# The first tile table lists 24 tiles in place of 16, and the pad rows are filled between row loads

**Profiler page.** One profiled execution on the slowest core, in us unless ns is written; L12 is line 12 of the kernel. 1 busy time (PEld: TensorE's weight loads), 2 busy tenths in 40 slices (PEclk: granted clock), 3 DMA queues, 4 the chain that ended last, 5 costly groups with the idle time before them and its releaser, 6 DMA issues. The chain is left out here.

```text
span 745.7 us, 19443 instructions
## 1 busy us (share of the span) xinstructions
PE 685.4 (92%) x5481; PEld 601.3 (81%) x5481; DVE 530.7 (71%) x1834; ACT 491.6 (66%) x1733; POOL 337.5 (45%) x361
## 2 busy tenths in 40 slices
PE   3999799999999899999999999999788899999854
PEld 3986699999995688888888888888578899999743
DVE  6588566666665777787878787877868577777653
ACT  5776566666664478887777778777645566666643
POOL 4200644444433654446666666352645344544500
PEclk9999899999999999999999999999979999999978
DMA  9940344544442211111111111010335434433299
GB/s 308 307 135 1 109 144 142 146 132 128 130 118 83 88 33 40 30 29 59 58 59 58 64 60 66 15 58 5 106 92 168 133 121 128 124 124 127 72 328 347
DMA packets 57864, 83.41 MB, mean 112 GB/s; under 512 B 9520, under 2 KB 43827, under 8 KB 57780
## 3 DMA queue, kind: packets, MB, share of 16 engines
q1 hardware_dynamic: 44772, 47.63, 20.4%
q0 software_dynamic: 13008, 34.69, 14.8%
HBM read 45.77 MB, written 37.44 MB: 112 GB/s over the span
## 5 line engine op out<-in xcount | busy, mean ns | idle before, releaser
L1690 PE MATMUL CC<-w_hi,turned_parts 128*128 x568 | 174.7, 349 | 0.0
L689 POOL DMA_INDIRECT shared<-h_rows,tok_i x71 | 69.7, 982 | 116.5 <-DVE tok_i L1162 42.8
L1690 PEld LDWEIGHTS CC<-w_hi,turned_parts 128*128 128x128 f32 x568 | 105.7, 193 | 0.3 <-issue 0.2
L706 POOL DMA_INDIRECT y_rows<-shared,y_dest x71 | 69.9, 985 | 75.2 <-DVE y_dest L1268 45.6
L722 POOL TENSOR_TENSOR pr<-pr,prec 128x1024 f32<-128x1024 f32 x31 | 58.7, 1894 | 84.0 <-DVE prec L1463 83.9
L768 ACT ACTIVATE shared<-CC 128x176 f32<-128x176 f32 x142 | 45.1, 318 | 73.2 <-PE CC L1690 73.2
L1690 PE MATMUL CC<-w_lo,turned_parts 128*128 x284 | 92.9, 327 | 0.0
L859 ACT ACTIVATE pr<-SS,nmax 128x128 f32<-128x128 f32 x256 | 90.6, 404 | 1.4 <-DVE nmax L1433 1.4
L739 POOL DMA_INDIRECT h_regions<-h_store,dest x64 | 62.7, 979 | 42.6 <-DVE dest L1355 25.2
L1249 DVE TENSOR_TENSOR shared<-shared,CC 128x176 f32<-128x176 f32 x142 | 47.9, 337 | 47.5 <-ACT shared L768 43.7
L730 POOL DMA_INDIRECT yg<-y_rows,slot_i x64 | 62.3, 974 | 34.0 <-DMA y_rows<-shared 15.5
(11 more groups left out here) (349 smaller groups left out, 2011.3 us busy)
## 6 DMA issues: line engine op xcount, KB each, us to landing
yg<-h_regions SPq DMA_DIRECT2D x71, 129.0 KB
y_rows<-shared SPq DMA_DIRECT2D x71, 128.0 KB, 1.7
w_lo<-y_rows SPq DMA_DIRECT2D x9, 512.0 KB, 8.3
x_sb<-in_x_dram SPq DMA_DIRECT2D x8, 512.0 KB, 8.6
out_dram<-x_sb SPq DMA_DIRECT2D x16, 256.0 KB, 5.8
w_hi<-y_rows SPq DMA_DIRECT2D x7, 512.0 KB, 11.7
w_lo<-in_gupT_dram SPq DMA_DIRECT2D x2, 1408.0 KB, 12.0
h_regions<-pad_rows SPq DMA_DIRECT2D x15, 129.0 KB, 2.4
```

What stands on the lines that cost most here:

```text
L689: pool.indirect_dma_start(out=rows[:, s % RING, 0:D], out_offset=None, in_=h_dram[:, :], in_offset=bass.IndirectOffsetOnAxis(ap=tok_i[:, s ...
L706: pool.indirect_dma_start(out=y_dram[0:TOPK * TOKENS, :], out_offset=bass.IndirectOffsetOnAxis(ap=y_dest[:, s:s + 1], axis=0), in_=y_sb[:, ...
L1690: i = pe.matmul(CC[:, 512 * (u % 2):512 * (u % 2) + GU], rows_part[:, u % 2, c * P:(c + 1) * P], weights, start=(n == 1), stop=(n == 3 * DC))
```

**Timings so far.**

| what | before |
| --- | --- |
| median of 3 runs (lowest to highest) | 746.86 us (745.64 to 747.02) |
| profiled execution, its own time | 747.47 us |
| its span in the trace | 745.7 us |
| TensorE busy over the span | 685.4 us (92%) |
| VectorE, ScalarE, GpSimd busy | 530.7 us (71%), 491.6 us (66%), 337.5 us (45%) |
| TensorE busy, granted clock, 560 to 570 us | 8.01 of 10 us, 1.00 |
| the same, 570 to 580 us | 9.14 of 10 us, 1.00 |
| the same, 580 to 590 us | 8.74 of 10 us, 0.83 |
| the same, 590 to 600 us | 10.00 of 10 us, 1.00 |
| VectorE busy, 560 to 570 us | 9.40 of 10 us |

**Task.**

```python
def _L0_ffn_ref(x, gate_up_proj, down_proj, router_w):    # E = 8 experts, H = 176, TOP_K = 2
    h = x.reshape(-1, D)
    probs = jax.nn.softmax((h @ router_w.T).astype(jnp.float32), axis=-1)
    vals, idx = lax.top_k(probs, TOP_K)
    vals = vals / vals.sum(axis=-1, keepdims=True)
    combine = jnp.zeros((T, E)).at[jnp.arange(T)[:, None], idx].add(vals)
    def step(acc, per_expert):
        gup, dp, cw = per_expert
        gate, up = jnp.split(h @ gup.T, 2, axis=-1)
        y = jax.nn.silu(gate) * up @ dp.T
        return (acc + cw[:, None] * y, None)
    ...
x = x + 0.5 * _L0_ffn_ref(_layernorm(x), gate_up_proj, down_proj, router_w)
x = x + _L0_attn_ref(_layernorm(x), ...)
x = x + 0.5 * _L0_ffn_ref(_layernorm(x), gate_up_proj, down_proj, router_w)
```

**Modification.** The first table lists 24 tiles in place of 16. The eight pad stores, which stood in one group ahead of the load of tile 13, are issued one by one, each ahead of one of the loads of tiles 13 to 20. One bank for each kind of turn is used for tiles 0 to 7 in place of 0 to 15; from tile 8 on two banks take turns. `EARLY_ROUNDS` (EARLY // 4) goes from 4 to 6 with it, so that on ScalarE and VectorE the steps of the first 26 tiles are written out ahead of the loop in place of the first 18.

```diff
-EARLY = 16
+EARLY = 24
+ONE_BANK = 8
+FIRST_PAD = 13
 EARLY_BLOCKS = 20
 TAIL_TURN = TILES + 1
 EARLY_ROUNDS = EARLY // 4
...
         def early(r, u):
 
-            return r is R[1] and u < EARLY
+            return r is R[1] and u < ONE_BANK
...
-            def fill_pads():
-                sp.wait_ge(T["pads_at"], 1)
-                regs = [sp.alloc_register(f"pad_at{e}") for e in range(E)]
-                sp.load(regs, pad_i[0:1, :])
-                for e in range(E):
-                    at = sp.snap(regs[e], min_val=e * REGION, max_val=e * REGION + TOKENS)
-                    sp.dma_start(h_regions[bass.ds(at, P), :], pad_rows[:, :]).then_inc(T["pads"], 16)
+            pad_regs = [sp.alloc_register(f"pad_at{e}") for e in range(E)]
+
+            def fill_pad(e):
+                if e == 0:
+                    sp.wait_ge(T["pads_at"], 1)
+                    sp.load(pad_regs, pad_i[0:1, :])
+                at = sp.snap(pad_regs[e], min_val=e * REGION, max_val=e * REGION + TOKENS)
+                sp.dma_start(h_regions[bass.ds(at, P), :], pad_rows[:, :]).then_inc(T["pads"], 16)
...
                     for n in range(min(8, SLOT_TILES - first)):
                         s = first + n
-                        if s == EARLY - 3:
-                            fill_pads()
+                        if FIRST_PAD <= s < FIRST_PAD + E:
+                            fill_pad(s - FIRST_PAD)
```

**After the run.**

| what | before | after |
| --- | --- | --- |
| median of 6 runs each (lowest to highest) | 746.25 us (744.74 to 747.02) | 743.17 us (741.51 to 744.54) |
| profiled execution, its own time | 747.47 us | 741.51 us |
| its span in the trace | 745.7 us | 739.8 us |
| tile 7 turned to tile 15 turned | 21.62 us | 17.96 us |

A forecast was written before the change was run, and what follows sets the result against it. The prediction took TensorE to bound the second expert layer, interrupted by the late load of tile 13. Its sum was 746.9 - 4.1 (wait and slow clock) - 0.2 (tables) = 742.6 us, range 740.6 to 745.2 us.

The forecast's parts named there:

- The stall of tile 13: Second expert layer: eight pad stores issued ahead of tile 13's load make TensorE wait; one store ahead of each load removes it.
- the stall's term: Tiles 12 to 15, second expert layer: 2.3 us of waiting and 1.8 us of slow clock go, 4.1 us together.
- The clock: TensorE after the wait for tile 13's rows: granted clock 0.83 between 580 and 590 us; the 1.8 us it cost goes.
- Two banks bring next to nothing: Second expert layer from tile 8 on: a tile takes TensorE 2.01 us with one bank and 2.00 us with two.
- The tables: VectorE's second table has 48 tiles in place of 56, the first grows by the same work; net 0.2 us gained.
- The rival, that a pad ahead of each load delays its landing beyond 6 us: Eight tiles each wait about 1 us, clock stays low, about 751 us; chance of slower by over 0.2% 0.03.

**Why the prediction was right, and where a size was off.**

**The stall of tile 13: right, and the main cause.** The prediction said that the eight pad stores, issued in one group ahead of the load of tile 13, were what stopped TensorE, and that one store ahead of each load would take the stall away. Before, the load's last condition was met at 572.18 us, but the load went out at 576.67 and landed 4.55 us later; TensorE waited 2.1 us by the trace. After, it went out at 570.61, 0.8 us behind its condition, and the step from tile 12 to tile 13 fell from 4.28 to 2.01 us. With the group put back and all else as changed, that step was 4.64 us and the time 746.2 us, a ratio to the kernel before of 0.9999 (0.9978 to 1.0021). With the kernel before changed in nothing but pads issued two by two, the time was 741.99 us, 0.9943 (0.9924 to 0.9963). So the group ahead of this one load is the main cause of the measured 3.1 us: with the group alone put back the gain is gone, and with the group alone spread out the gain is there.

**The size of the stall's term: too large by 0.8 us.** The prediction put it at 4.1 us, 2.3 of waiting and 1.8 of slow clock, against a pace of 2.0 us for each of three tiles. From tile 12 to tile 15 the kernels took 9.90 and 6.59 us, so 3.3 us came back. The wait had its size (2.27 us). The slow clock was sized against a base that does not exist: the step from tile 13 to 14 is 2.53 us in the kernel after, with the clock at 1.00, where by the program TensorE loads the next eight weight addresses, and 2.3 to 2.6 us in five other runs without the stall. The two steps after the stall fell from 3.00 and 2.62 to 2.53 and 2.05 us, 1.04 us and not 1.8. A small part (0.16 us) came from taking the start of tile 15 from the chain of waits, 587.04, where the timeline has 586.88.

**The clock: right.** It was said that with no gap ahead of it the slow clock goes. The granted clock from 580 to 590 us was 0.83 before and is 1.00 after; with the group back it was 0.83 again. The windows of before in 2 us steps (length, then busy us of TensorE, its weight loads, VectorE, ScalarE and GpSimd, the granted clock, the DMA share, GB/s) place it:

```profile
578.00:580.00 2.00, 1.14 (x10) 0.92 (x8) 1.32 (x5) 1.03 (x4) 0.98 (x1) 1.00 1.04 189
580.00:582.00 2.00, 0.74 (x5) 0.74 (x6) 0.00 (x0) 0.26 (x1) 0.98 (x1) 1.00 0.53 171
582.00:584.00 2.00, 2.00 (x11) 1.92 (x10) 0.99 (x4) 0.87 (x4) 0.00 (x0) 0.54 0.52 145
584.00:586.00 2.00, 2.00 (x11) 2.00 (x10) 1.02 (x4) 0.77 (x2) 0.15 (x1) 0.60 0.23 61
```

In the chain of waits of before a matmul into SS takes 0.21 us in the slow stretch and 0.12 us outside it:

```profile
583.61 0.21 PE SS L1711
...
586.57 0.12 PE SS L1711
```

The Trainium skill, in "TensorE: Matmul & The Clock Gate", section "What's actually happening", says that the gate has two levels, half rate (1.2 GHz) for an array that has been idle and the full 2.4 GHz for a busy one. By that, the 0.54 granted between 582 and 584 us is almost all at the low level, and the trace agrees, with a stall of 2.1 us ahead of it.

**Two banks bring next to nothing: right in the main.** With one bank kept to tile 15 the tiles 9 to 15 took 12.59 us, as with two. Tiles 7 to 9, where VectorE makes the second table, took 5.52 us against 5.37, so the second bank gave 0.15 us. The timed runs don't resolve it: that kernel's median is 741.83 us, where the changed kernel has 743.17.

**The tables: the right size.** I put the net of the longer first table and the shorter second one at 0.2 us. Tiles 7 to 9 took 5.70 us with 56 tiles in the second table (the kernel before with pads two by two) and 5.52 us with 48, one bank in both: 0.18 us. The longer first table costs nothing that shows: from the attention's first projection to tile 0 it is 267.36 us before and 267.32 us after.

**The rival, that a pad ahead of each load delays its landing beyond 6 us: did not happen.** DMA share stays between 0.58 and 0.81 from 572 to 584 us, where it was up to 1.04, and no turn waits for rows. The loads of tiles 13 and 14 landed 2.92 and 3.17 us after their issue.

**The sum.** 3.3 us from the stall, 0.18 from the table and 0.15 from the second bank are 3.6 us, and the stretch from tile 7 to tile 15 measured 3.66. The prediction had 4.3. The timed runs gave 3.1 us (1.6 to 4.1), which holds 3.66; their half microsecond less is not explained by any stretch of the trace, and the intervals are too wide to make it a finding. That the forecast time of 742.6 us came within 0.6 us of the measured 743.17 is in part luck: the forecast gain of 4.3 us was 1.2 us too large, and it was taken from a median of before of 746.86 us in three runs, which became 746.25 in six.

**Why the group hurt.** It took both of its halves, the late issue and the traffic. From its last condition to the moment TensorE wants its rows the load of tile 13 has 6.8 us. Before, it went out 4.5 us behind the condition and landed 4.55 us later, 9.05 us together, and TensorE's step was 2.27 us longer. With 1.06 MB in one store ahead of the load, issued 0.4 us behind its condition, the load landed after 5.61 us, and TensorE did not wait. With thirteen one-row stores ahead of it, it went out 3.6 us late and landed after 2.02 us, and TensorE did not wait either. A load 4.5 us late with a landing of 2.0 us would still come 0.3 us early; that is an estimate from these runs, and such a kernel was not run. The Trainium skill, in "DMA: Bandwidth & Descriptors", section "Latency and other measured facts", says that access to HBM becomes slower under high load. The trace agrees in kind: the landings of 4.55 us (4.89 with the group put back) began where the DMA share was 1.03 to 1.11, that of 2.02 us where it was 0.42 to 0.71. How much of it is waiting behind the pads in the queue and how much is slower memory was not told apart.

**What to carry to other kernels.**

Housekeeping transfers that share an in-order issuing engine with just-in-time loads belong between those loads, one or two at a time: eight in a row held the load back by 4.5 of the 6.8 us that it had, and its landing took 2.5 us longer than behind one-row stores. Before a table or a buffer is enlarged to make room for that, try the spreading alone; here it brought all of the gain that the timed runs resolve (741.99 us), with nothing else changed. When a stall is priced, take the pace without it from the same place of another stretch (here each eighth tile is slower), not from the common step.

**What the runs showed of the hardware that was not expected.**

- In the kernel before, the stores that SyncE issued with addresses from registers went out every 0.52 to 0.55 us, once 0.63 (eight in 4.15 us). Those with constant addresses and one row went out every 0.28 to 0.30 us, but for the first gap of 0.38 to 0.39 (eight in 2.39, thirteen in 3.88 us). The issue itself took 0.33 to 0.36 us in the first case, once 0.43, and mostly 0.25 us in the second; in the first case register steps stand between the stores.
- 1024 rows of 1032 bytes in one store held SyncE for only 0.43 us and landed after 6.4 us. A load of 129 KB issued behind it landed after 5.61 us, one issued behind thirteen one-row stores after 2.02 us.
- The same code of tiles 0 to 7, whose granted clock in steps of 10 us is between 0.66 and 1.00, took 25.96 us in one run and 26.80 in another. This stretch and the first 271 us (269.85 to 271.89 in the profiles) carry most of the scatter between executions, so that two single profiles 5.9 us apart held 3.7 us of change.
